# Column-tiled mean products for nine layer norms in a cross-attention and recurrent block

### What is the reference?

```python
def _ln(x, w, b, eps=1e-05):
    m = x.mean(-1, keepdims=True)
    v = ((x - m) ** 2).mean(-1, keepdims=True)
    return (x - m) / jnp.sqrt(v + eps) * w + b

xa = _ln(x, ln1_w, ln1_b)                # before the mixing and the r, k, v, w, g projections
...
x1 = x + og * g @ Wo.T                   # og: the normed output of the recurrence
xc = _ln(x1, ln2_w, ln2_b)               # before the feed-forward part
...
return x1 + rr * (kk @ Wfv.T)
```

### What was edited?

The mean of one norm becomes three pieces instead of one. `r_mean` now makes 16 products: for each channel tile and each of the four sequences, a 128x32 stationary against 112 columns, into 32 partitions of one bank. ScalarE copies the 128x112 result to SBUF (`r_mean_copy`), and four products with the `widen` matrices spread it over all partitions into another bank (`r_mean_wide`), from which the subtraction reads as before. The scheduler's durations are changed with it: 3.05 us on TensorE becomes 0.8, 0.2 on ScalarE and 0.8. There is one `mean` tile for all norms, so that a copy waits for the spread of the norm before.

```diff
     def norm(tag, x_ready):
...
-        mean = work("PE", 3.05, "r_mean", tag, after=x_ready, bank=True)
+        sums = work("PE", 0.8, "r_mean", tag, after=x_ready, bank=True)
+        copied = work("ACT", 0.2, "r_mean_copy", tag, of=sums)
+        mean = work("PE", 0.8, "r_mean_wide", tag, after=[copied], bank=True)
...
+RNORMS = [piece[1] for piece in PLAN if piece[0] == "r_mean_copy"]
...
+        MEAN_WIDE = event("mean_spread")
...
+        MEAN_SB = event("mean_copied")
...
+        mean = sb(ctx, "mean", [P, L])
...
             def r_mean(tag, bank):
-                claim(bank, (CEN, (tag, CT - 1)))
+                hf = 0 if tag == FIRST_L3 else tag[2]
+                claim(bank, (MEAN_SB, (tag,)))
                 for ct in range(CT):
                     q.wait_ge(*X_SET.at(x_source(tag), ct))
-                    m = e.matmul(norm_stat(tag, bank), ones[:, :], norm_place(tag)[0][ct], start=ct == 0, stop=ct == CT - 1)
+                    for s in range(HB):
+                        m = e.matmul(ps[part(s), bank, 0:L], ones[:, 0:32], x[:, ct, hf, s * L:(s + 1) * L], start=ct == 0, stop=ct == CT - 1)
                 m.then_inc(*MEAN.mark(tag))
+
+            def r_mean_wide(tag, bank):
+                q.wait_ge(*MEAN_SB.at(tag))
+                claim(bank, (CEN, (tag, CT - 1)))
+                for s in range(HB):
+                    m = e.matmul(ps[:, bank, s * L:(s + 1) * L], widen[:, s, :], mean[:, :], start=True, stop=True)
+                m.then_inc(*MEAN_WIDE.mark(tag))
...
+            def r_mean_copy(tag, bank):
+                q.wait_ge(*MEAN.at(tag))
+                n = RNORMS.index(tag)
+                if n:
+                    q.wait_ge(*MEAN_WIDE.at(RNORMS[n - 1]))
+                e.activation(mean[:, :], ps[:, bank, 0:L], ACT.Copy).then_inc(*MEAN_SB.mark(tag))
...
             def r_cen(tag, ct, bank):
                 src, cen, _ = norm_place(tag)
-                q.wait_ge(*MEAN.at(tag))
+                q.wait_ge(*MEAN_WIDE.at(tag))
```

More of the change, by code:

```diff
@@ L1262, in barrier @@
                 barrier_waits(q, place)
-            does = {f.__name__: f for f in (linear, linear_by_input, score0, turn0, weigh0, norm_a, norm_m, norm_b, norm_c, r_product, r_mean,
+            does = {f.__name__: f for f in (linear, linear_by_input, score0, turn0, weigh0, norm_a, norm_m, norm_b, norm_c, r_product, r_mean, r_mean_wide,
                                             r_var, r_wide, r_widey, r_hidden, r_mix, r_dec_in, r_dec, r_own, r_spread, r_gather, r_centre, r_dev, value, key,
@@ L1591, in weigh @@
                     e.activation(q_pair[0][:, :, bb * L:(bb + 1) * L], o_raw, ACT.Copy).then_inc(*HI.mark("o", group, bb))
-            does = {f.__name__: f for f in (weights, linear, linear_by_input, score0, turn0, norm_a, norm_m, norm_b, norm_c, barrier, r_sq, r_std,
+            does = {f.__name__: f for f in (weights, linear, linear_by_input, score0, turn0, norm_a, norm_m, norm_b, norm_c, barrier, r_mean_copy, r_sq, r_std,
                                             r_state, r_aff, r_hi, r_take, r_tanh, r_tanh2, r_decay, r_start, r_centred, r_stdy, r_gn,
```

### What does the profiler show before the change?

How to read it: one execution, slowest core, us unless ns; L and a number is a source line. 1 busy time by engine, 2 the same in 40 slices (tenths; PEclk the granted TensorE clock), 3 DMA queues, 4 the chain that set the end, 5 groups by cost and what they waited for, 6 DMA issues and landing times.

```text
span 3236.6 us, 37037 instructions
## 1 busy us (share of the span) xinstructions
PE 2947.6 (91%) x14360; PEld 2256.2 (70%) x14360; DVE 1807.4 (56%) x3488; ACT 1222.6 (38%) x2714; POOL 707.1 (22%) x308
## 2 busy tenths in 40 slices
PE   8988988998987899999899999798999998999979
PEld 4533334443443698888798888678888887888868
DVE  1138878588795355555455455445455455546444
ACT  1122322322333344444444344444344344444343
POOL 0025634445543011211111111120211111111101
PEclk9987889998888999999999999899999999999979
DMA  4310011010113000101100101230101110110111
GB/s 185 150 62 27 26 51 39 26 65 15 38 39 117 11 29 27 53 27 40 40 27 27 53 27 40 62 118 14 53 27 40 40 40 14 53 34 33 40 39 64
DMA packets 29630, 154.64 MB, mean 48 GB/s; under 512 B 5312, under 2 KB 10432, under 8 KB 13968
## 3 DMA queue, kind: packets, MB, share of 16 engines
q1 hardware_dynamic: 29456, 152.27, 13.6%
HBM read 150.29 MB, written 1.84 MB: 47 GB/s over the span
## 4 chain that ended last, share of the span: by engine, by line
PE 71%; DVE 14%; ACT 8%; issue 3%; POOL 2%; DMA 2%; SPq 0%; ACTq 0%; DVEq 0%; POOLq 0%
PE ps L995 13%; PE ps L1089 12%; PE ps L1201 5%; PE ps L1203 5%; PE ps L1202 5%; PE ps L1220 4%; PE ps L1218 4%; PE ps L1219 4%; PE ps L1255 3%; PE ps L1008 3%; ACT w_hi L1297 3%; DVE scratch L1871 2%; PE ps L1242 2%; DVE buf L1784 2%; PE ps L1129 2%
## 5 line engine op out<-in xcount | busy, mean ns | idle before, releaser
L906 POOL TENSOR_TENSOR w_lo<-raw,w_hi 128x2048 fp32r<-128x2048 f32 (+1 forms) x80 | 331.7, 4146 | 1873.2 <-ACT w_hi L1297 1873.2
L1218 PE MATMUL ps<-ctx_hi,w_hi 128*128 128x376 f32 x1024 | 349.9, 342 | 3.3 <-DVE q_lo L1628 2.6
L1219 PE MATMUL ps<-ctx_lo,w_hi 128*128 128x376 f32 x1024 | 345.9, 338 | 0.0
L1220 PE MATMUL ps<-ctx_hi,w_lo 128*128 128x376 f32 x1024 | 345.3, 337 | 0.0
L1918 POOL TENSOR_TENSOR buf<-buf,r 128x896 f32<-128x896 f32 x128 | 275.3, 2155 | 274.8 <-DVE buf L1784 224.1
L1201 PE MATMUL ps<-w_hi,ctx_hi 128*128 128x512 f32 (+1 forms) x768 | 308.5, 402 | 8.6 <-DVE ctx_lo L906 4.8
L1202 PE MATMUL ps<-w_lo,ctx_hi 128*128 128x512 f32 (+1 forms) x768 | 304.3, 396 | 0.0
L1203 PE MATMUL ps<-w_hi,ctx_lo 128*128 128x512 f32 (+1 forms) x768 | 303.6, 395 | 0.0
L1568 ACT ACTIVATE scratch<-ps,soft 112x376 f32<-112x376 f32 x256 | 147.1, 574 | 406.4 <-DVE soft L1867 406.3
L1255 PE MATMUL ps<-pt,v_hi 128*128 128x224 f32 (+1 forms) x768 | 221.3, 322 | 63.6 <-DVE pt L906 63.6
L1784 DVE TENSOR_TENSOR_SCAN buf<-w,ps 128x448 f32<-128x448 f32 x256 | 269.5, 1073 | 12.7 <-PE ps L1168 6.8
(11 more groups left out here) (232 smaller groups left out, 6161.1 us busy)
## 6 DMA issues: line engine op xcount, KB each, us to landing
raw<-weights SPq DMA_DIRECT2D x80, 1024.0 KB, 4.8
plain<-weights SPq DMA_DIRECT2D x40, 1024.0 KB, 4.8
row_raw<-ctxT SPq DMA_DIRECT2D x16, 188.0 KB, 2.4
r<-ctxT SPq DMA_DIRECT2D x3, 752.0 KB, 6.9
k<-ctxT SPq DMA_DIRECT2D x3, 752.0 KB, 9.5
w<-ctxT SPq DMA_DIRECT2D x3, 752.0 KB, 12.3
v<-ctxT SPq DMA_DIRECT2D x3, 752.0 KB, 15.0
x<-xT SPq DMA_DIRECT2D x2, 896.0 KB, 13.7
```

Of the source, the lines that this page charges most:

```text
L906: return e.tensor_tensor(dst, src, hi.bitcast(F32), ALU.subtract)
L1218: e.matmul(ps[:, bank, 0:SP], hi, ctx_pair[0][:, bb, ct, :], start=ct == 0, stop=False)
L1219: e.matmul(ps[:, bank, 0:SP], hi, ctx_pair[1][:, bb, ct, :], start=False, stop=False)
L1220: m = e.matmul(ps[:, bank, 0:SP], lo, ctx_pair[0][:, bb, ct, :], start=False, stop=ct == CT - 1)
```

### How long did it take before?

| | before |
|---|---|
| time, median of 3 runs | 3244.8 us |
| time of the profiled execution | 3238.39 us |
| span in the profile | 3236.6 us |
| PE busy | 2947.6 us (91%) |
| VectorE busy | 1807.4 us (56%) |
| ScalarE busy | 1222.6 us (38%) |
| GpSimd busy | 707.1 us (22%) |
| chain that ended last, by engine | PE 71%, DVE 14%, ACT 8%, issue 3% |

### What happened to the run time?

The kernel needs nearly the same time, 0.37% more.

The change made the kernel slower: 3254.98 us (median of 6 runs, 3251.88 to 3258.67) against 3245.65 us before (6 runs, 3241.21 to 3247.52). The medians lie 9.3 us apart. The ratio of the two kernels is 1.0037, with a 95% interval of 1.0026 to 1.0048, which is about 12 us.

What follows compares the result with a forecast made beforehand. The prediction took TensorE's products as most of the recurrent stage's chain that ends last. Nine cheaper means would save 2.7 us (latency only) to 9 us (gaps filled), about 5 us expected: 3240 us, range 3228 to 3255 us.

Steps and rivals of the forecast that it cites:

- the sum: Recurrent stage, nine norm means: 2.7 us less if only latency is gained, 9 us if gaps fill; about 5 us expected.
- the band that was given 0.30: Whole kernel: a time within 0.2% of before, chance 0.30, beside 0.44 for faster and 0.26 for slower.
- the reordering: Recurrent stage: the scheduler's new durations reorder all of it, moving the time by as much as the sum either way.
- The sum for the mean itself: One norm's mean on TensorE: 2.12 us instead of 3.1; first product to end of spread 2.80 us against 3.1.
- the 9 us less of the sum: TensorE over nine norms: about 1.0 us less per norm, 9 us in all, if other products fill the gaps.
- the hop to ScalarE: Between a norm's sums and its copy: 0.27 us until ScalarE begins, part of the 2.80 us.
- the 2.9 us that the mean waits "in two places": Norm mean's input: it rarely waits, 2.9 us in two places, so overlap with a late last tile is seldom lost.
- That this reaches the end: Recurrent stage to kernel end: the nine norms' gain of 2.7 to 9 us shortens the kernel, about 5 us expected.
- The way to the other side: Four or five norms on the chain: 3 us product before the spread, or copy behind longer ScalarE pieces; near 3253 us.

### Why was the prediction wrong?

The prediction said 3240 us, 5 us faster; measured was a ratio of 1.0037 (1.0026 to 1.0048), some 12 us slower (9 us by the medians). The median of 3255 us lies at the upper end of the range of 3228 to 3255 us, which had been drawn wide for a reordering of unknown sign. The chances did not fit the sum either: 5 us are 0.15%, inside the band that was given 0.30, while faster by over 0.2% was given 0.44.

**The main cause of the outcome is the order of the pieces, not the pieces.** A list scheduler inside the kernel orders the recurrent stage by assumed durations. Given 0.8, 0.2 and 0.8 us for the three new pieces (sums, copy and spread), it interleaved the two halves of the sequences differently on every engine. With the same new instructions in the old order the kernel took 3243.0 us against 3243.3 before; with the old mean products in the new order it took 3260.9 us; and with the copy counted as 0.3 instead of 0.2 us, the same instructions in yet another order, 3242.1 us.

- **The step that failed** is the one that took the reordering as spread. The prediction wrote that it "can move it by as much as the sum in either direction, hence the width of my range", and kept its centre at the sum, 5 us off. The reordering was the largest term, +10 to +12 us (from 1.0006 and 3243.0 us with the new pieces in the old order to 1.0037 and 3255.0 us with the change), and its sign could be read beforehand: the scheduler's own plan of the stage ends at 891.6 us with the change and at 880.8 us before. In the traces the stage ends 14.4 us later.
- **The sum for the mean itself held.** It counted 0.97 us for the sums, 1.15 us for the spread and 2.80 us from the first sum to the end of the spread. Measured in the old order: 0.97, 1.15 and 2.5 us, with 0.26 us for the copy, against 3.0 to 3.2 us for the old mean. Over the nine norms these products took 19.3 us of TensorE instead of 28.6, the 9 us less of the sum. The 0.3 us by which the way from first sum to spread was counted too long lie in the hop to ScalarE and in the copy, 0.08 and 0.26 us instead of 0.27 and 0.35. One row was misread, without weight in the sum: the 2.9 us that the mean waits "in two places" are one place, the first norm at 161 us, counted once for the weight load (1.8 us) and once for the product (1.1 us).
- **That this reaches the end did not hold.** The prediction carried 2.7 to 9 us from nine norms to the end. TensorE was in fact busy 6.0 us less in the stage with the new pieces in the old order (797.6 against 803.5 us), and the time stayed the same, 1.0006 (0.9996 to 1.0016). From the start of the mean to the last scaling, five norms of that kernel became only 0.24 us shorter on average. In the timelines VectorE runs the norm's subtractions and scalings between pieces of the recurrence; that this took up the rest is a reading of them and was not tested.
- **The way to the other side that it named** was a 3 us product between mean and spread in four or five norms, ending near 3253 us. The time came out near that, 3255 us, and three norms have such a product, but it was not the reason, so the agreement is luck: with each spread moved directly behind its copy the kernel took 3256.0 us, ratio 1.0044.
- **Where the loss lies:** in the second half of layer L1, between the last addition of the output product and the last update of x, 100.8 us after the change against 84.8 before. The sums of its second norm begin 11 us after their input is complete instead of 0.7, since TensorE is given products of the other half first. VectorE is given four own-value pieces (products of r, k and a vector for the other half's recurrence), 9.86 us, ahead of the norm's inverse; before, it took the inverse first and two of these pieces, 4.6 us, around the scaling. Moving the norm alone one product earlier in the plan brought back 4.5 of the 16 us in the trace and little in the time (3252.4 us, ratio 1.0034): three of the four pieces then stood ahead of the scaling. Which of the displaced pieces carries which part of the 16 us stays open.

The granted clock of TensorE carries a part of the loss, and it follows the order. In the stretch named last it was 1.00 of full speed before, 1.00 with the same new instructions in the old order, and 0.93 after the change. From 699 to 709 us of the trace after it was 0.50, the lower of its two levels of 1.2 and 2.4 GHz; it fell while TensorE had one short product (0.68 us) between waits of 2.4 and 1.8 us. A product of the feed-forward part took 5.45 us there, and 3.0 us once the clock had risen. These are about 2.4 of the 16 us. Averaged over the stage the clock does not separate the kernels: 0.89 before, 0.86 after, and 0.88 both with the new pieces in the old order (1.0006) and with the old products in the new order (1.0061). To the end of the stage the same instructions keep TensorE busy 809.4 us in the order of the change and 797.6 us in the old order. So 11.8 of the 15.4 us between those two stages show as products that last longer or follow less closely, and only the rest as idle time; how they divide was not worked out.

### What carries over to other kernels?

Where a kernel orders its work by assumed durations, a change to these durations is a change to all engines' orders: compute the plan's end before and after, and test the new instructions in the old order, so that the two effects are measured apart. The plan's end is a warning and no forecast: 880.8 us became 3243 us in time, 879.2 us 3242 and 891.6 us 3255, but 884.6 us became 3252, nearly as slow as the change. Make the plan's durations those of the trace (the copy took 0.26 us and was counted as 0.2), and try neighbouring values: a plan that moves by 12 us for 0.1 us is a draw, not a design. A saving on the engine with the most busy time need not reach the end: here 6.0 us less of TensorE in the stage left the time as it was.

### What did the runs show of the hardware?

The sums took 0.97 us where four products with a full 128x128 stationary and the same moving columns took 3.0 to 3.2 us, 3.1 to 3.3 times as long. The Trainium skill, "TensorEngine Tiling (Array Packing)", section "Theoretical Speedup", gives a speedup of up to 4 times for a dimension of at most 32; the trace stays below that.

The own-value pieces on VectorE are one instruction of one shape, and took from 0.65 to 2.6 us. One that took 0.65 us, at 700.7 us of the trace before, ran while GpSimd was idle; the four in a row after the change took 2.5 to 2.6 us each, 9.86 us together, while GpSimd ran its own tensor operations without a pause. The timeline after:

```profile
672.58 9.86 DVE L1781 SCALAR_TENSOR_TENSOR tmp_a<-r,vec,k 128x448 f32<-128x448 f32 x4 [0.70 <-ACT r L1463]
672.63 11.76 POOL L1940 TENSOR_TENSOR buf<-buf,r 128x896 f32<-128x896 f32 x5 [12.20 <-ACT r L1463]
```

The Trainium skill, "SBUF — State Buffer", section "Who interferes with whom", says that a VectorE instruction with two SBUF inputs contends with a GpSimd instruction that reads SBUF; the trace agrees, 2.5 to 2.6 us beside GpSimd against 0.65 us without it. The scheduler counts 1.1 us for such a piece, so four of them in a norm's way cost more than twice what the plan holds.
